# One more split tile in layer 2, with its neighbour's rest formed by an adding DMA

## The edit

Tile 4 of layer 2 is split as well, together with tile 5. VectorE forms the rest of tile 4 alone. For tile 5, ScalarE writes the negated rounded copy into `rest`, and a DMA on GpSimd's queue adds the products from the ring to it. TensorE multiplies that rest in a pass of its own between tiles 9 and 10. `mult2` counts in the new order, and a pair of tiles now waits for the later one of its two slots in that order. GpSimd issues the gathers at most six units ahead, with the adding DMAs between them.

```diff
--- before.py
+++ after.py
@@ -29,9 +29,13 @@
 PAIRS2 = T2 // 2
 RING = 8
 
-SPLIT = ((2, 3), (5,), (10, 11), (12, 13))
+SPLIT = ((2, 3), (4, 5), (10, 11), (12, 13))
 RESTS = (2, 3, 6, 7)
 GRING = 2
+ADDED = 5
+ADD_K, ADD_N = 1, 1
+MULT_ORDER = (0, 1, 2, 3, 4, 6, 7, 8, 9, 5, 10, 11, 12, 13, 14, 15)
+AHEAD = 6
 WHOLE = tuple(q for q in range(T2) if not any(q in group for group in SPLIT))
 ORDER2 = WHOLE + tuple(q for group in SPLIT for q in group)
 NW = len(WHOLE)
@@ -130,6 +134,7 @@
         s_w1_ready, s_w2_part, s_w2_rest = sem("s_w1_ready"), sem("s_w2_part"), sem("s_w2_rest")
         s_pair1, s_far, s_pair2 = sem("s_pair1"), sem("s_far"), sem("s_pair2")
         s_part_x, s_split_x, s_part, s_rest = sem("s_part_x"), sem("s_split_x"), sem("s_part"), sem("s_rest")
+        s_minus, s_added = sem("s_minus"), sem("s_added")
         s_mult1, s_mult2 = sem("s_mult1"), sem("s_mult2")
         s_x1, s_x2 = sem("s_x1"), sem("s_x2")
         s_top1, s_t1, s_top2, s_t2 = sem("s_top1"), sem("s_t1"), sem("s_top2"), sem("s_t2")
@@ -142,7 +147,11 @@
             return unit * len(MULT1) + MULT1.index(tile) + 1
 
         def mult2(unit, q):
-            return unit * T2 + q + 1
+            return unit * T2 + MULT_ORDER.index(q) + 1
+
+        def feat_free(unit, q):
+            n = unit * T2 + q - RING
+            return mult2(n // T2, n % T2) if n >= 0 else 0
 
         def pair2(unit, p):
             return unit * PAIRS2 + p + 1
@@ -174,12 +183,22 @@
             pool.wait_ge(s_ids, 32)
             nc.gpsimd.tensor_tensor(idx[:], ids_sb[:], offs_sb[:].to_broadcast([P, U * NG]), ALU.add).then_inc(s_idx, 1)
             pool.wait_ge(s_idx, 1)
+            def add_feat(u):
+                pool.wait_ge(s_minus, u + 1)
+                pool.dma_start(rest[:, ADD_K % GRING, ADD_N, :], feat2[:, ADDED % RING, :],
+                               accum_op=ALU.add).then_inc(s_added, 16)
+
             gather(0)
             gather(1)
-            for u in range(2, U):
+            for u in range(2, AHEAD):
                 gather(u)
                 store(u - 1)
-            store(U - 1)
+            for u in range(U):
+                if u + AHEAD < U:
+                    gather(u + AHEAD)
+                if u + AHEAD <= U:
+                    store(u + AHEAD - 1)
+                add_feat(u)
 
         @block.sync
         def _(sp):
@@ -299,7 +318,8 @@
                 split_far(u)
 
             def form_rest(u, k):
-                q, n = SPLIT[k][0], len(SPLIT[k])
+                q = SPLIT[k][0]
+                n = len(SPLIT[k]) - (k == ADD_K)
                 slot = q % RING
                 dve.wait_ge(s_part, group(u, k))
                 nc.vector.tensor_tensor(rest[:, k % GRING, 0:n, :], feat2[:, slot:slot + n, :],
@@ -314,7 +334,7 @@
                     if i == 0 and j >= T1:
                         rolled(u, j)
                         rolled(u, j + 1)
-                    past = u * T2 + q + 2 - RING
+                    past = max(feat_free(u, q), feat_free(u, q + 1))
                     if past > 0:
                         dve.wait_ge(s_mult2, past)
                     slot = q % RING
@@ -361,6 +381,10 @@
                     act.wait_ge(s_mult2, mult2(u - 1, SPLIT[k - GRING][-1]))
                 nc.scalar.activation(part[:, k % GRING, 0:n, :], feat2[:, slot:slot + n, :], ACT.Copy).then_inc(s_part, 1)
 
+            def negate(u):
+                nc.scalar.activation(rest[:, ADD_K % GRING, ADD_N, :], feat2[:, ADDED % RING, :], ACT.Copy,
+                                     scale=-1.0).then_inc(s_minus, 1)
+
             def drain1(u, samples):
                 act.wait_ge(s_mult1, (u + 1) * len(MULT1))
                 if u >= 1:
@@ -406,6 +430,7 @@
                     drain2(t - 1, first)
                 round_part(t, 0)
                 round_part(t, 1)
+                negate(t)
                 if t >= 1:
                     drain2(t - 1, second)
                 drain1(t + 1, range(UB))
@@ -415,6 +440,7 @@
             drain2(U - 2, first)
             round_part(U - 1, 0)
             round_part(U - 1, 1)
+            negate(U - 1)
             drain2(U - 2, second)
             round_part(U - 1, 2)
             round_part(U - 1, 3)
@@ -456,7 +482,11 @@
                 ps = x2_ps[:, u % 2]
                 if u >= 2:
                     pe.wait_ge(s_x2, u - 1)
-                for q in range(T2):
+                for q in MULT_ORDER:
+                    if q == ADDED:
+                        pe.wait_ge(s_added, 16 * (u + 1))
+                        chunks(ps, w2_part[:, PLACE[q] - NW, :], rest[:, ADD_K % GRING, ADD_N, :],
+                               False, False).then_inc(s_mult2, 1)
                     for k, tiles in enumerate(SPLIT):
                         if q != tiles[0]:
                             continue
@@ -466,8 +496,9 @@
                             chunks(ps, w2_rest[:, PLACE[g] - NW, :], part[:, k % GRING, n, :], False, False)
                         pe.wait_ge(s_rest, group(u, k))
                         for n, g in enumerate(tiles):
-                            chunks(ps, w2_part[:, PLACE[g] - NW, :], rest[:, k % GRING, n, :],
-                                   False, g == T2 - 1).then_inc(s_mult2, 1)
+                            if g != ADDED:
+                                chunks(ps, w2_part[:, PLACE[g] - NW, :], rest[:, k % GRING, n, :],
+                                       False, g == T2 - 1).then_inc(s_mult2, 1)
                     if q in WHOLE:
                         pe.wait_ge(s_pair2, pair2(u, q // 2))
                         chunks(ps, w2_sb[:, PLACE[q], :], feat2[:, q % RING, :], q == 0, q == T2 - 1).then_inc(s_mult2, 1)
```

## What the kernel has to compute

```python
def _cin_layer(h, h0, W, b):
    x = jnp.einsum('bhd,bmd,ohm->bod', h, h0, W.reshape(W.shape[0], h.shape[1], h0.shape[1]))
    return jax.nn.relu(x + b[None, :, None])
x1 = _cin_layer(h0, h0, W1, b1)                  # W1: 128 x 1024
direct2 = _cin_layer(x1[:, :64], h0, W2, b2)     # W2: 128 x 2048
z = jnp.sum(jnp.concatenate([x1[:, 64:], direct2], axis=1), axis=-1)
h = jnp.maximum(jnp.concatenate([z, dense_ctx], axis=1) @ W_top1 + b_top1, 0.0)
h = jnp.maximum(h @ W_top2 + b_top2, 0.0)
y = h @ W_top3
```

## Baseline

| | |
|---|---|
| time, median of 3 runs | 1110.41 us (1109.74 to 1110.68) |
| the profiled execution | 1108.58 us, its span 1106.8 us |
| TensorE (PE) busy | 1071.3 us, 97% |
| VectorE (DVE) busy | 1004.0 us, 91% |
| ScalarE (ACT) busy | 549.6 us, 50% |
| GpSimd (POOL) busy | 288.2 us, 26% |
| chain that ended last | PE 94%, DVE 2%, DMA 2%, issue 1% |
| DMA | 217.48 MB, mean 197 GB/s |

### One profiled run, no edit

The page is one execution under the profiler, slowest core; times in us unless marked ns, Lnnn a source line. Parts: engine busy times, 40 slices in busy tenths (PEclk is TensorE's granted clock), DMA queues, the critical chain, the costliest instruction groups (busy, mean ns, idle before and its releaser), DMA issues.

```text
span 1106.8 us, 10379 instructions
## 1 busy us (share of the span) xinstructions
PE 1071.3 (97%) x3144; PEld 584.0 (53%) x3144; DVE 1004.0 (91%) x519; ACT 549.6 (50%) x2221; POOL 288.2 (26%) x195
## 2 busy tenths in 40 slices
PE   1699999999999999999999999999999999999999
PEld 0255555555555555555555554555555555555555
DVE  2599999899999999999999999999999999999972
ACT  0245564445565544456454456554455645445634
POOL 7888888888870000000000000000000000000000
PEclk9899999999999999999999999999999999999999
DMA  6975555776565566644456654446664445665200
GB/s 214 343 270 196 201 220 214 267 259 227 205 210 193 199 228 228 217 163 162 163 209 228 229 190 153 168 173 228 228 218 162 159 164 209 228 228 182 105 20 1
DMA packets 70539, 217.48 MB, mean 197 GB/s; under 512 B 11905, under 2 KB 12417, under 8 KB 70354
## 3 DMA queue, kind: packets, MB, share of 16 engines
q1 hardware_dynamic: 63410, 204.48, 51.6%
q0 software_dynamic: 7072, 12.33, 3.6%
HBM read 174.82 MB, written 8.39 MB: 166 GB/s over the span
## 4 chain that ended last, share of the span: by engine, by line
PE 94%; DVE 2%; DMA 2%; issue 1%; ACT 0%; POOL 0%; SPq 0%; DVEq 0%
PE x_ps L431 91%; DVE feat L321 1%; PE x_ps L438 1%; DMA xa<-x 1%; PE x_ps L490 1%; DVE rest L305 1%; DMA roll<-rows 1%; ACT x L371 0%; PE x_ps L481 0%; PE x_ps L480 0%; POOL gathered L164 0%; DMA gathered<-in_table,idx 0%; DVE feat L280 0%; DMA offs_sb<-in_offs 0%; DMA rows<-gathered 0%
## 5 line engine op out<-in xcount | busy, mean ns | idle before, releaser
L431 PE MATMUL x_ps<-feat,w_sb 128*128 128x512 f32 x1664 | 743.4, 597 | 31.5 <-DVE feat L280 29.4
L321 DVE TENSOR_TENSOR feat<-xa,roll 128x2048 f32<-128x2048 f32 x256 | 578.2, 2285 | 34.4 <-PE x_ps L431 30.5
L431 PEld LDWEIGHTS x_ps<-feat,w_sb 128*128 128x128 f32 x1664 | 314.7, 191 | 387.1 <-issue 368.5
L362 ACT ACTIVATE part<-feat 128x2048 fp32r<-128x2048 f32 (+1 forms) x128 | 217.2, 1698 | 174.0 <-DVE feat L321 174.0
L305 DVE TENSOR_TENSOR rest<-feat,part 128x2048 fp32r<-128x2048 f32 (+1 forms) x128 | 258.1, 2017 | 4.7 <-ACT part L362 4.7
L164 POOL DMA_INDIRECT gathered<-in_table,idx x128 | 252.3, 1971 | 38.9 <-issue 38.7
L380 ACT ACTIVATE x_ps<-x_ps,b_sb 128x64 f32<-128x64 f32 x512 | 148.1, 296 | 117.4 <-PE x_ps L431 117.4
L431 PE MATMUL x_ps<-part,w_part 128*128 128x512 f32 x448 | 178.8, 480 | 0.4 <-ACT part L362 0.4
L280 DVE TENSOR_TENSOR feat<-same,roll 128x2048 f32<-128x2048 f32 x64 | 146.3, 2285 | 33.7 <-DMA roll<-rows 33.7
L371 ACT ACTIVATE x<-x_ps,b_sb 128x64 f32<-128x64 f32 x512 | 152.9, 395 | 7.2 <-PE x_ps L431 7.2
L371 ACT ACTIVATION_READ_ACCUMULATOR x<-x_ps,b_sb 128x1 f32 x512 | 142.8, 290 | 0.0
(11 more groups left out here) (24 smaller groups left out, 59.9 us busy)
## 6 DMA issues: line engine op xcount, KB each, us to landing
roll<-rows SPq DMA_DIRECT2D x256, 512.0 KB, 6.6
xa<-x SPq DMA_DIRECT2D x64, 512.0 KB, 3.4
same<-rows SPq DMA_DIRECT2D x32, 512.0 KB, 4.2
x_sides<-rows SPq DMA_DIRECT2D x128, 128.0 KB, 5.6
rows<-gathered POOLq DMA_DIRECT2D x62, 128.0 KB, 5.6
gathered<-in_table,idx POOLq DMA_INDIRECT x128, 5.7
w_sb<-in_w SPq DMA_DIRECT2D x1, 1024.0 KB, 5.1
same<-in_wt1z SPq DMA_DIRECT2D x2, 256.0 KB, 3.1
```

What stands on the lines that cost most here:

```text
L321: nc.vector.tensor_tensor(feat2[:, slot:slot + 2, :], xa[:, i, :].unsqueeze(1).to_broadcast([P, 2, N]), roll[:, u % BS, j:j + 2, :], ALU.m ...
L362: nc.scalar.activation(part[:, k % GRING, 0:n, :], feat2[:, slot:slot + n, :], ACT.Copy).then_inc(s_part, 1)
L431: last = nc.tensor.matmul(ps[:, c * BANK:(c + 1) * BANK], w, x[:, c * BANK:(c + 1) * BANK], start=start, stop=stop)
```

## Expected

TensorE bounds the kernel before; after, a loop with VectorE does: 8.82 + about 0.4 + 27.70 = 36.9 us a unit, 4.2 us more, 133 us over 32 units, so 1110 + 133 = 1243 us, range 1230 to 1280.

## On the chip

Run time went up by 12.9%.

The changed kernel takes 1254.26 us (median of four runs, 1252.12 to 1255.97) against 1110.46 us before: a ratio of 1.1295, 95% interval 1.1273 to 1.1317, or 143.8 us more. The prediction was 1243 us with a range of 1230 to 1280.

What follows compares the result with a forecast made beforehand.

Steps and rivals of the forecast that it cites:

- the wait for tile 13's ring slot: VectorE's product of tiles 12 and 13 waits for the tenth multiplication instead of the sixth: 4.2 us more a unit.
- The four operations on VectorE: Product of 12 and 13, rest of 10 and 11, product of 14 and 15, rest of 12 and 13: 8.82 us.
- The length of the loop: VectorE's 8.82 us, about 0.4 us of handovers and TensorE's 27.70 us: 36.9 us a unit, 4.2 us more.
- handovers from one engine to the other: Between VectorE and TensorE in the loop: about 0.4 us a unit, estimated from the 0.2 us gaps.
- TensorE's 27.70 us: TensorE's 32.36 us of work a unit less the 4.66 us of 20 rounded passes during VectorE's four operations.
- The adding DMA is hidden: Add lands at 31 of the 36.4 us at hand; one taking 12 us or more would lengthen the loop.
- The way in which the time could have ended on the other side: Slack covers the wait on tile 13's slot, only saved TensorE work counts: 1099 us; chance of faster 0.03.
- TensorE's saved 0.34 us a unit: Splitting tile 4 replaces four full f32 passes by six rounded, 1.74 against 1.40 us: 11 us over 32 units.

## Review

### Why the prediction was right, and where its terms were off

**The cause is the wait for tile 13's ring slot.** The prediction said that moving tile 5's last pass (its rest by the rounded weights) behind tile 9 closes a loop: VectorE can't write tiles 12 and 13 until that pass is over, and TensorE can't multiply the rests of tiles 12 and 13 until VectorE has gone through four operations. Both traces and three runs show this. Before, VectorE idled 0.81 us there, and after the change 5.89 us. With the pass back in its place and all else kept the kernel took 1114.5 us instead of 1254.3. With the pass left behind tile 9 and the slot released by the adding DMA it took 1114.3 us, although the rest of tiles 12 and 13 still waited for the pass. With the adding DMA and the negated copy taken out and the pass left behind tile 9 it took 1255.3 us. So the wait on the moved pass makes about 140 of the 144 us, and the adding DMA adds nothing while that wait stands.

**The four operations on VectorE.** The prediction gave them 8.82 us, as in the trace before. 8.95 us passed from 519.75 to TensorE's start on the rests at 528.70, the handover included.

**The length of the loop.** 36.9 us were predicted, as VectorE's 8.82 us, 0.4 us of handovers from one engine to the other and TensorE's 27.70 us. TensorE waits once a unit for the rests of tiles 10 and 11. Of the 31 units between the first of these waits and the last, 24 took 36.99 to 37.15 us, six took 38.13 to 38.21, and the last, which has no layer 1 in it, 35.95: 37.21 us on average, where a unit took 32.72 before. This is the term that was too small. (The prediction's product was off by 1 us as well: 4.2 us over 32 units is 134 us, not 133.) About 0.1 us a unit, 3 us in all, is missing in the plain units: without any wait a unit is 32.42 us of TensorE's work, not 32.36, and the rest lies in the handovers, which were an estimate. The six longer units are 1.15 us longer each, 7 us in all, and the reason is TensorE's clock, of which the prediction said nothing. Here is one of the six on TensorE, and then windows over it: length, busy us of each engine, PEclk (the granted clock as a share of 2.4 GHz), DMA share, GB/s.

```profile
337.00 2.08 PE L457 MATMUL x_ps<-rest,w_part 128*128 128x512 f32 x4 [2.72 <-DVE rest L325]
...
342.28 1.47 PE L457 MATMUL x_ps<-rest,w_part 128*128 128x512 f32 x4
343.59 1.88 PE L457 MATMUL x_ps<-feat,w_sb 128*128 128x512 f32 x4
```

```profile
337.00:339.20 2.20, 2.20 (x5) 1.83 (x6) 2.20 (x2) 0.00 (x0) 0.00 (x0) 0.50 1.00 385
339.20:341.50 2.30, 2.30 (x7) 1.75 (x7) 2.30 (x2) 0.00 (x0) 0.00 (x0) 0.50 0.74 271
341.50:346.00 4.50, 4.50 (x13) 2.79 (x12) 4.50 (x3) 0.63 (x1) 0.00 (x0) 0.82 0.96 336
346.00:350.00 4.00, 4.00 (x10) 1.71 (x9) 4.00 (x4) 2.47 (x16) 0.00 (x0) 1.00 0.41 166
```

TensorE had idled 2.72 us, and the clock was at 0.50, its lower level of 1.2 GHz, until about 6 us after it resumed (the mean of 0.82 from 341.50 to 346.00 puts the rise near 343.1). The other five of the six show the same stretch, and no other unit does. A rounded pass then takes 0.43 us instead of 0.233. The rests of tiles 12 and 13 are ready at about 341.3 us, but TensorE gets to them at 342.28 and to the f32 passes at 343.59. That is 6.59 us after it resumed. In a unit whose clock recovered sooner (TensorE resumed at 524.30, the first slow pass took 0.43 us, those from 527.68 on 0.233) the f32 passes began after 5.44 us: there the slow passes were hidden under VectorE's operations. The Trainium skill, page "TensorE: Matmul & The Clock Gate", section "What's actually happening", says that the clock has just these two levels and that it follows how busy the engine has been. The traces agree: before the change the clock was 1.00 in the windows from 200 to 1000 us, where TensorE was busy all the time.

**The start.** 3 us more are lost before the loop begins: the first products of layer 2 started at 48.72 us before and 51.69 us after, with the waits for the first loads longer. The prediction had no term for it. They started at 50.09 us in the kernel without the negated copy and the adding DMA, and at 50.50 in the one with layer 1 drained first, each in one profiled execution. What lengthens these first loads was not tried.

**The adding DMA is hidden.** The prediction placed its landing 31 us into the loop and 5 us ahead of need, with a plain transfer's 6.6 us. Its median was 4.6 us from issue to landing. In the unit at 500 us the copy was written at 506.81, and the add was issued at 507.11 and landed 4.8 us later, at 511.9: 29.1 us into the loop and 7 us before the pass at 518.69.

**The way in which the time could have ended on the other side.** The prediction named 1099 us: only TensorE's saved 0.34 us a unit would count. The saving is real. Where nothing else was in the way, a unit took 32.42 us instead of 32.72. But the whole kernel didn't get it in any run. Without the moved wait it took 1114 us, 0.3 to 0.4% more than before, because a second ring, which had been shorter than TensorE's time, had grown longer than it. It runs from the second product of layer 1 to the third of layer 2 on VectorE (9.5 us), through ScalarE's rounding of two tiles instead of one (1.91 against 1.06 us), its negated copy (1.04 us) and its drains (10.1 us together), the load issues (6.9 us) and the landing of the rolls (6.7 us): 33.2 us. VectorE waited 36.2 us for rolls in the 700 us from 300 to 1000 us, 2.8 us before. With the pass in its place, leaving the adding DMA out as well gave 1113.0 us. Draining layer 1 ahead of the older unit's layer 2 brought 28 of 29 units to 32.42 us, but the kernel took 1120.0 us. In the profiled execution (1117.9 us) a late add held TensorE for 11.9 us once. That the runs differ by up to 13 us (1117.9 to 1130.9) fits more or fewer such delays, but only one execution was profiled.

### What to carry to other kernels

When a pass is moved later, list every buffer that it holds and find who writes each next: here a pass of 0.47 us moved back by four whole tiles cost 4.4 us a unit, through a ring slot that its engine didn't need for itself. The price of such a wait can be read as a loop: the other engine's operations until it can hand over, plus this engine's work from there to the release. Release a buffer by its last reader: here that is the adding DMA, and no pass of TensorE reads the slot of tile 5. Before spending ScalarE's idle share, look at what is queued behind the new work.

### What the runs showed of the hardware

Gathers on GpSimd took longer while VectorE was at work, and by far the longest stood right behind an adding DMA. In the kernel before, gathers took up to 3.03 us while VectorE had no recorded gap:

```profile
252.63 3.02 POOL L164 DMA_INDIRECT gathered<-in_table,idx  x1 [0.30 <-issue]
```

In the changed kernel the first gather of a unit started at 508.32 and took 6.48 us: it ended at 514.80, 0.94 us after VectorE's work had ended at 513.86, and 0.94 us is also the shortest that a gather takes. The next took 0.99 us while VectorE idled:

```profile
507.11 0.92 POOL L188 DMA_DIRECT2D rest<-feat  x1 [24.36 <-ACT rest L385]
508.32 6.48 POOL L173 DMA_INDIRECT gathered<-in_table,idx  x1 [0.30 <-issue]
515.10 0.99 POOL L173 DMA_INDIRECT gathered<-in_table,idx  x1 [0.30 <-issue]
```

Of the 25 gathers that follow an adding DMA there, 24 took 5.92 to 6.49 us; none of the other 103 took more than 3.04 us. With the pass in its place, where VectorE has hardly any gaps, 19 of those 25 took 15.3 to 18.1 us and none of the others more than 3.1 us. One of the 19 ran from 487.42 to 505.50, and VectorE's only gap of that time began at 504.57, again 0.93 us before the end. The mean of all gathers rose from 1.97 us before to 3.97 us, and GpSimd's busy time from 288.2 to 573.9 us. With layer 1 drained first two took 20.30 and 12.40 us, while VectorE ran without a recorded gap from 210.47 to 258.8 us; they ended at 244.73 and 257.44, so a gap isn't the only thing that ends one. VectorE's work alone is not enough for such lengths: with the pass in its place and the adding DMA left out VectorE had as few gaps, and no gather took more than 3.03 us. An adding DMA just ahead isn't always needed either: with the pass behind tile 9 and no adding DMA one gather took 16.89 us. VectorE's operations themselves kept their 2.28 us, and the issue of an adding DMA its 0.9 us. What the adding DMA does to the gather behind it stays open; the traces show what stood side by side. The Trainium skill, page "SBUF — State Buffer", section "SBUF: two separate sides", says that VectorE and GpSimd share a pair of ports as an exclusive lock, and that a VectorE operation with two inputs in SBUF contends with a GpSimd operation that reads SBUF. The traces fit in part: VectorE's operations here are of that kind, the gather reads its indices from SBUF, and the 6.48 us gathers ended 0.94 us after VectorE fell idle. The page has the lock held for one instruction, and the gather of 18.08 us lay beside nine VectorE operations in a row, so one such hold doesn't account for it. The Trainium skill, page "DMA: Bandwidth & Descriptors", section "SWDGE vs HWDGE vs iDMA", has accumulation during a DMA on GpSimd's queue alone. Here the adds stood in one stream with the gathers, and in one unit an add that TensorE needed stood behind two long ones.
